# Placing half of the down projections inside the attention iterations, and narrowing one operand from 256 to 192 columns

## The diff under test

Down chains 0 and 1 follow gate/up chain 7, down chains 2 and 3 follow chain 9, and 4 and 5 follow chain 11, each ahead of that iteration's product with v. Chains 6 and 7 stand between the last transposes and 8 to 11 at the old place. Gate/up chains 8 to 11 use other bank pairs than before (1, 0, 0, 1), and chains 9 and 11 wait for the down results to be combined out of theirs. VectorE combines results 0 and 1 in iteration 4, 2 and 3 in iteration 5, each behind the gating of the odd chain. The low hidden values multiply D = 192 columns.

```diff
+        def pair_of(c):
+            return GU0 + 2 * ([0, 1] * 4 + [1, 0, 0, 1])[c]
...
-                if c >= 2:
+                if c == 8 or c == 10:
+                    wait(pe, S["hts"], g, HC, c)
+                elif c == 9 or c == 11:
+                    wait(pe, S["comb"], g, CS, c - 7)
+                elif c >= 2:
                     wait(pe, S["hts"], g, HC, c - 1)
...
-                    dst = bank(GU0 + 2 * (c % 2) + up, 128, TOK)
+                    dst = bank(pair_of(c) + up, 128, TOK)
...
-                if n in (0, 2):
-                    wait(pe, S["hts"], g, HC, HC - 1 + n // 2)
+                if n % 2 == 0 and n < 8:
+                    wait(pe, S["hts"], g, HC, (7, 9, 11, 12)[n // 2])
...
-                if n >= 4:
+                if n >= 8:
                     wait(pe, S["comb"], g, CS, n - 3)
...
-                    cols = 2 * D if hs is h_hi else 256
+                    cols = 2 * D if hs is h_hi else D
...
                     if ffn:
-                        gate_up(g + -1, 2 * k, attn) if k < PH else down(g + -1, 0)
-                        if k == PH:
-                            down(g + -1, 1)
+                        gate_up(g + -1, 2 * k, attn) if k < PH else down(g + -1, 6)
                     if attn and k >= 1:
                         transpose_p(g, 2 * k - 1)
                     if ffn:
-                        gate_up(g + -1, 2 * k + 1, attn) if k < PH else down(g + -1, 2)
-                        if k == PH:
-                            down(g + -1, 3)
+                        gate_up(g + -1, 2 * k + 1, attn) if k < PH else down(g + -1, 7)
+                        if 3 <= k < PH:
+                            down(g + -1, 2 * k - 6)
+                            down(g + -1, 2 * k - 5)
...
-                    for n in range(4, CS):
+                    for n in range(8, CS):
                         down(g + -1, n)
...
                     if ffn and k >= 1:
                         gated(g + -1, 2 * k - 1)
                         hidden(g + -1, 2 * k - 1)
+                    if ffn and k >= 4:
+                        combine(g + -1, 2 * k - 8)
+                        combine(g + -1, 2 * k - 7)
```

More of the change, by code:

```diff
@@ L625, in tanh_gate @@
                     wait(act, S["h_los"], g, HC, c - 3)
-                af(th[:, c % 4, :], bank(GU0 + 2 * (c % 2), 128, TOK), ACT.Tanh, scale=0.5).then_inc(S["tanhs"], 1)
+                af(th[:, c % 4, :], bank(pair_of(c), 128, TOK), ACT.Tanh, scale=0.5).then_inc(S["tanhs"], 1)
             def high_hidden(g, c):
@@ L843, in gated @@
                 t = th[:, c % 4, :]
-                v.scalar_tensor_tensor(out=t, in0=t, scalar=1.0, in1=bank(GU0 + 2 * (c % 2), 128, TOK), op0=ALU.add,
+                v.scalar_tensor_tensor(out=t, in0=t, scalar=1.0, in1=bank(pair_of(c), 128, TOK), op0=ALU.add,
                                        op1=ALU.mult).then_inc(S["silus"], 1)
@@ L850, in hidden @@
                 v.scalar_tensor_tensor(out=th[:, c % 4, :], in0=th[:, c % 4, :], scalar=0.5,
-                                       in1=bank(GU0 + 2 * (c % 2) + 1, 128, TOK),
+                                       in1=bank(pair_of(c) + 1, 128, TOK),
                                        op0=ALU.mult, op1=ALU.mult).then_inc(S["hts"], 1)
@@ L861, in combine @@
                 if n == 0:
+                    wait(dve, S["st_out"], g, 16 * OUT_MOVES, 0)
+                if n == NT:
                     wait(dve, S["cws"], g, 1, 1)
-                    wait(dve, S["st_out"], g, 16 * OUT_MOVES, 0)
                 wait(dve, S["dn_pe"], g, CS, n + 1)
@@ L946, in step @@
                 if ffn:
-                    for n in range(4):
+                    for n in (6, 7):
                         combine(g + -1, n)
@@ L952, in step @@
                     features_low(xT, (1, 2), S["xev_a"], g + 1, S["xev_d"])
-                if ffn:
-                    for n in range(4, 7):
-                        combine(g + -1, n)
                 if nxt2:
@@ L958, in step @@
                 if ffn:
-                    for n in range(7, 10):
+                    for n in (8, 9):
                         combine(g + -1, n)
@@ L963, in step @@
                 if ffn:
-                    for n in range(10, CS):
+                    for n in (10, 11):
                         combine(g + -1, n)
```

## The program it belongs to

```python
x_kept = take_along_axis(x, top_k(layernorm_gb(x) @ w + b, int(N * 0.7)))      # 87 of 125 tokens
h = x_kept
h = h + softmax(q @ k.T * 64**-0.5) @ v @ w_out + b_out                          # q, k, v = split(layernorm(h) @ w_qkv)
y = layernorm(h)
shared = silu(y @ shared_gate) * (y @ shared_up) @ shared_down                   # 192 -> 384 -> 192
routed = sum over e of combine_w[e] * (silu(y @ gate[e]) * (y @ up[e]) @ down[e])  # 3 experts, top 2
out = h + shared + routed
```

## Where the time went without the edit

| what | value |
|---|---|
| time, median of three runs | 2249.6 us |
| profiled execution, its own time | 2250.85 us |
| span in the profile | 2249.1 us |
| granted TensorE clock, mean over the span | 0.985 |
| TensorE busy | 2173.3 us, 97% |
| VectorE busy | 1669.8 us, 74% |
| ScalarE busy | 1318.8 us, 59% |
| GpSimd busy | 791.8 us, 35% |
| share of the chain that ended last: gate and up (L473) | 27% |
| down (L491) | 15% |
| output projection (L504) | 8% |

### One profiled run, no edit

How to read it: one execution, slowest core, us unless ns; L and a number is a source line. 1 busy time by engine, 2 the same in 40 slices (tenths; PEclk the granted TensorE clock), 3 DMA queues, 4 the chain that set the end, 5 groups by cost and what they waited for, 6 DMA issues and landing times.

```text
span 2249.1 us, 59543 instructions
## 1 busy us (share of the span) xinstructions
PE 2173.3 (97%) x18560; PEld 2074.5 (92%) x18560; DVE 1669.8 (74%) x5326; ACT 1318.8 (59%) x5147; POOL 791.8 (35%) x1189
## 2 busy tenths in 40 slices
PE   3699999999999999999999999999999999999997
PEld 2599999999999999999999999999999999999997
DVE  4477777777777777777777777777777877777765
ACT  2675556665556665556665556665556665556662
POOL 2433334333333333334333333333334333333323
PEclk9599999999999999999999999999999999999998
DMA  4211110011110011110011110011110011110000
GB/s 116 76 32 37 36 31 22 19 35 35 35 31 23 17 35 35 35 31 21 19 35 35 35 32 22 19 34 35 35 31 21 20 35 35 35 31 22 17 21 10
DMA packets 60803, 72.25 MB, mean 32 GB/s; under 512 B 14820, under 2 KB 46820, under 8 KB 60760
## 3 DMA queue, kind: packets, MB, share of 16 engines
q1 hardware_dynamic: 51544, 63.02, 10.3%
q0 software_dynamic: 9216, 8.69, 1.6%
HBM read 28.78 MB, written 8.55 MB: 17 GB/s over the span
## 4 chain that ended last, share of the span: by engine, by line
PE 94%; DMA 2%; issue 1%; POOL 1%; ACT 1%; DVE 1%; SPq 0%; POOLq 0%; DVEq 0%; ACTq 0%
PE ps L473 27%; PE ps L491 15%; PE ps L402 14%; PE ps L504 8%; PE ps L405 8%; PE ps L425 6%; PE ps L433 6%; PE ps L450 6%; PE ps L365 2%; DMA h<-in_x_dram,idx 1%; PE ps L347 1%; PE ps L357 0%; DMA th<-n_L_ffn_routed_gate_dram 0%; POOL h L1086 0%; ACT p L612 0%
## 5 line engine op out<-in xcount | busy, mean ns | idle before, releaser
L1146 POOL TENSOR_TENSOR h_lo<-th,h_hi 128x348 fp32r<-128x348 f32 x384 | 357.0, 947 | 463.7 <-ACT h_hi L631 462.8
L473 PE MATMUL ps<-yT,w_hi 128*128 128x348 f32 x1536 | 496.5, 324 | 0.0
L612 ACT ACTIVATE p<-ps,nmx 87x87 f32<-87x87 f32 x1536 | 487.0, 335 | 9.6 <-DVE nmx L828 9.6
L473 PE MATMUL ps<-yT,w_rest 128*128 128x348 f32 x1536 | 370.5, 323 | 0.0
L491 PE MATMUL ps<-w_down,h_hi 128*116 128x384 f32 x1152 | 331.3, 343 | 0.0
L612 ACT ACTIVATION_READ_ACCUMULATOR p<-ps,nmx 87x1 f32 x1536 | 319.8, 208 | 0.0
L1086 POOL DMA_INDIRECT h<-in_x_dram,idx x96 | 126.3, 1316 | 478.4 <-issue 430.0
L473 PEld LDWEIGHTS ps<-yT,w_hi 128*128 128x128 f32 x1536 | 292.9, 191 | 0.0
L473 PE MATMUL ps<-yT,w_lo 128*128 128x348 f32 x768 | 277.8, 362 | 5.9 <-DVE th L850 4.0
L473 PEld LDWEIGHTS ps<-yT,w_rest 128*128 128x128 f32 x1536 | 270.0, 189 | 0.0
L491 PE MATMUL ps<-w_down,h_lo 128*116 128x256 f32 x1152 | 261.0, 281 | 0.0
(11 more groups left out here) (118 smaller groups left out, 4559.0 us busy)
## 6 DMA issues: line engine op xcount, KB each, us to landing
v<-vt SPq DMA_DIRECT2D x64, 240.0 KB
xt<-in_x_dram SPq DMA_DIRECT2D x32, 336.0 KB
v<-vt SPq DMA_DIRECT2D x64, 144.0 KB
out_dram<-acc SPq DMA_DIRECT2D x32, 252.0 KB
v<-vt SPq DMA_DIRECT2D x64, 48.0 KB
v<-vt SPq DMA_DIRECT2D x64, 39.0 KB
v<-vt SPq DMA_DIRECT2D x64, 30.0 KB
h<-in_x_dram,idx POOLq DMA_INDIRECT x96, 4.0
```

What stands on the lines that cost most here:

```text
L473: last = mm(dst, w[:, c0:c0 + 128], yT[:, xk, :], start=(k == 0), stop=(k == 4))
L612: af(p[:, u % 2, b, :], ps[0:KEEP, u % 2, b * KEEP:(b + 1) * KEEP], ACT.Exp, scale=-1.0, bias=nmx[:, u // 2 % 2, u % 2, b:b + 1], accum_ou ...
L1146: q.tensor_tensor(h_lo[:, c, :], th[:, c % 4, :], h_hi[:, c, :].bitcast(F32), ALU.subtract).then_inc(S["h_los"], 1)
```

## Measured

The kernel now needs 7.4% more time.

The changed kernel took 2413.1 us (median of five runs, 2405.8 to 2433.4) against 2248.8 us: 1.074 times as long, with a 95% interval of 1.070 to 1.079. The change costs 164 us where 29 were forecast (2279 us against 2249.6; the terms of the sum gave 2277), and the time lies outside the range.

A forecast was written before the change was run, and what follows sets the result against it. TensorE was taken to bound the kernel where the change acts. 2249.6 us, minus 33 for the narrower operand, plus 60 for added waits, gave 2277 us; the forecast was 2279 us, range 2245 to 2364.

The forecast's parts named there:

- Moving the down chains wins nothing; it can only add waits.: TensorE where the down chains move: no idle time to fill, so the move by itself gains nothing and can add waits.
- Which wait ends last: Gate/up chain 11 and iteration 4 wait 0.7 us each, down chain 4 0.5: 1.9 us a step, 60 us over 31.
- The price of a stop: Added waits on TensorE: each costs just its length, 1.9 us a step, all on the path, 60 us in all.
- The narrow operand: Low down matmuls, 64 columns fewer: 0.44 ns a column saves 28 ns each, 33 us over 1152 matmuls.
- The feared loss of pace of fp32r under 256 columns: Low down matmuls at plain float32 pace: lose 44 ns each, 51 us in all, about 2360 us; one chance in three.

## Afterwards

### Why the prediction was wrong

The main cause of the measured outcome: two gate/up chains of every step, 8 and 10, now wait for the gating of the chain right ahead of them (7 and 9), which VectorE does only behind the row maxima of the next iteration. TensorE stands still for 1.5 us each time, 93 us in all. Behind 37 of the 62 stops of the profiled execution the granted clock then fell to half, which costs an estimated 66 us more there and 46 us in the execution of median time; each restart adds about 0.2 us to its idle time. The old kernel with only these two waits made stricter, and no down chain moved, took 2406 us, 156 of the 164 us; the changed kernel with only the row maxima put behind that gating fell from 2413 to 2286 us.

The direction, slower, was forecast with a chance of 0.75, and it came, but for the most part through waits that the forecast had not named. One of them could be read in the trace of the kernel before, where gate/up chain 10 starts at

```profile
1103.68 1.62 PE ps L473 x10
```

- **"Moving the down chains wins nothing; it can only add waits."** Right. The old kernel's TensorE had no idle time there, and with the gating early the placement still costs 51.5 us over the kernel with the narrow operand alone.
- **Which wait ends last: the step that failed.** The prediction let gate/up chains 9 and 11 wait 0.7 us for the combines of the down results, and down chain 4 half a microsecond for the gating of chain 10: 60 us. It passed over the chains ahead of them in the same lines of the diff. Chain 8 had needed the gating of chain 6, long done; its new bank pair is that of chain 7. The prediction itself put the end of the gating of chain 9 near 1105.05 in the old trace; chain 10, which now waits for it, had started at 1103.68, 1.4 us earlier, so the old trace already held this wait. Behind that stop the combines are done in time, and the forecast waits on them do not appear. With the gating put early, they don't appear either, and what was forecast for down chain 4 alone came as about 0.25 us ahead of all three pairs, 23 us.
- **The price of a stop.** It was taken as the length of the wait. Behind stops of 1.5 us the granted clock fell to 0.50 to 0.53 and ten matmuls took up to 3.27 us instead of 1.62. In the profiled execution TensorE was busy 66 us longer, in spite of 17.5 us that the narrow operand takes away when alone (2155.8 against 2173.3 us busy), so about 83 us. The granted clock says how much of this is the clock, as an estimate: 0.961 over 2431.7 us leaves out 95 us of full rate, 0.987 over the 2233.1 us of the kernel with the narrow operand alone 29, so 66 us. Some 7 are the hidden wait of the first down pair, and about 10 the restarts, 0.2 us each. The profiled execution is the slowest of the five; the one of median time has a granted clock of 0.969, and the same estimate gives 46 us for it. In the Trainium skill, the page "TensorE: Matmul & The Clock Gate", section "What's actually happening", says that "the default state is throttled, and activity releases the throttle", with levels of 1.2 and 2.4 GHz. The trace agrees that the clock falls back when TensorE pauses: 1.00 in the busy stretch before a stop, 0.53 in the stretch after it.
- **The last transposes.** Not priced at all. With one down chain instead of two between the last two transposes, TensorE waits 0.7 us for ScalarE's copy: 21 us. The copy comes no later than before, 1.4 us after the end of the product with v; but 0.85 us of down matmuls cover it where 1.79 us did.
- **The narrow operand: right in sign, wrong in size.** The slope between 384 and 256 columns (0.44 ns a column) gave 28 ns a matmul and 33 us. With this operand alone changed, measured were 12 ns and 15 us: from 256 to 192 columns the pace goes from 118 to about 106 ns only.
- **The feared loss of pace of fp32r under 256 columns** (51 us, one chance in three) is not there: alone, the narrow operand made the kernel faster, by a ratio of 0.993.

The parts add up: 2249 us, minus 15 for the width, plus 156 for the two waits (measured in the old kernel), 21 for the transposes and 7 for the first down pair make 2418 us, against 2413 measured.

### What to carry to other kernels

When a buffer is given out in a new order, list for every user which release it now waits for, and find that release in the order of the engine that makes it: what matters is what stands ahead of it there. An engine that works in program order can sit idle with the awaited work ready, behind an operation that waits for the very engine it holds up; here, exchanging two entries of its order won back 127 us. On a TensorE that is never idle, filling in work gains nothing, and a repeated stop costs more than its length.

### What the runs showed of the hardware

- The clock can fall after short stops. With TensorE busy for 1.26 of 2.70 us, and for 1.08 of 2.50, the granted clock of the next 3.3 us was 0.53 and 0.50. Stops of 0.7 us, one a step, left the mean at 0.987, as in the kernel without them.
- A stop costs more than its idle time even at full clock: ten matmuls that follow one took 1.87 us where they take 1.62 in a row without a stop.
- It is not the same in each step or run: with one stop a step the clock fell behind 11 of 31 and TensorE was busy for 21 us longer, with two it fell behind 33 of 62 and TensorE was busy for 60 us longer, and the five runs of the changed kernel differ by 1.1%, where those of the old one agree within 0.1%. What decides whether the clock falls was not isolated.
- fp32r matmuls of 384, 256 and 192 columns with 116-column weights followed one another at about 175, 118 and 106 ns. The last step is much shorter than in proportion; what sets the floor, the weight loads for one, was not tested.
